# Audio tower on eight cores: each block of samples as one host-made transfer, and another order for the first two gram products

## Chip, cores and metric

The kernel runs on all 8 cores of one Trainium2 chip. Every core works on its own share of the positions, with no traffic between cores. The metric is device time in microseconds of the slowest core; the median of three runs is used.

## What is computed

```
h = x[:, None, :]                       # (8, 1, 120000)
for w, g, b, s in seven layers:         # strides 5, 2, 2, 2, 2, 2, 2; taps 10, 3, 3, 3, 3, 2, 2; 128 channels
    h = conv1d(h, w, s)
    h = layernorm over channels(h) * g + b
    h = gelu(h)
h = layernorm(h) @ proj_w + proj_b      # (8, 374, 192)
h = h + attention(layernorm(h))         # 12 heads over batch entries, two kinds of scores
h = h + mixture_of_experts(layernorm(h))
```

Only the first layer reads the samples `x`, with 10 taps and stride 5.

## The kernel before, in words

Each core has 48 positions for each of the 8 batch entries. Its convolution tower runs in 6 steps (`STEPS`); a step takes 4096 columns of layer 0 and, one or more steps behind, the columns of layers 1 to 5 that follow from them. After the tower comes the part with projection, attention and experts, on the same engines.

**Layer 0.** The samples of one step (a block, numbered g = -1 to 4) lie in SBUF as `windows`: 80 partitions (2 halves x 10 taps x 4 chunks) by 512 columns of f32. Two buffers `X[0]`, `X[1]` take turns. The norm of layer 0 isn't taken from its output but from the samples: with the centred weights' Gram matrix, masked to equal chunks (`gram`), the variance is a quadratic form. For each block this takes, in order:

- `gram_z` (PE, L553): the gram product, two f32 passes of 80x512 into a PSUM bank (`gram_bank`, for block 0 the bank that the program calls `Y`)
- `gram_q` (DVE, L831): multiplies it with the windows into `window_products`
- `gram_v` (PE, L558): sums over the chunks, eight small passes of 8 columns
- `gram_rsqrt` (DVE, L794 to L802, then the spreading copy L842 into `window_scales`)
- `gram_r` (PE, L565): turns the spread roots, four transposes
- `gram_scale` (DVE, L858, L860, L862): scales the windows, then writes them as a high and a low f16 half, `windows_high_low`. SP copies these into `windows_stacked` (L486), from which the later layer 0 matmuls (L659) read; the first four units of the opening (L652, L653, L655) read `windows_high_low` straight.

**The opening** is an order written out by hand on each engine. PE: idle products "loads" (L532, which only keep PE's clock up), a transpose of the centred first weights (L538), "expanded", the Gram matrix (L541), "masked", `gram_z(-1)`, "products", `gram_v(-1)`, `gram_z(0)`, "roots", `gram_r(-1)`, "scaled", then it waits for the stacked weights, and goes on with layer 0 units 0 and 1, `gram_v(0)`, units 2, 3 and 4, `gram_r(0)` and the first convolution of layer 1 (`conv(G0, 1, 0, 2)`, matmuls of L615). DVE: row sums (L827) as soon as the rows constants are in, `gram_q(-1)`, means of the first weights, `gram_rsqrt(-1)`, `gram_q(0)`, `gram_scale(-1)`, centring and splitting of the layer 1 weights (L948, L952, L953), `gram_rsqrt(0)`. GpSimd makes `w_stacked` (L1183) from the rows constants after the row sums. `START_FILL` holds the numbers of idle products of 128x512 f16.

**Transfers.** In the opening SP issues the small constants, half of block -1, the rows constants, the layer 1 weights, block 0 and the other convolution weights; ACT issues the lasting constants (identity and gains, needed by the first transpose) and the other half of block -1. A block is four issues: the host gives the samples as a matrix of 5 rows, and each issue takes five rows by 2048 samples into 20 partitions of 2 KB.

```python
for j in halves:
    for k5 in range(2):
        p = j * 40 + k5 * 20
        start = (g + 1) * STEP0 + j * 2048 + k5
        src = d["x5"][:, start:start + 2048]
        eng.dma_start(X[k][p:p + 20, :], src.rearrange("k (q n) -> k q n", q=QUAD)).then_inc(x_in[k], 16)
```

In step n SP stacks the second half of block n - 1, loads block n + 1, then weights for the later part, then stacks the first half of block n.

Of the kernel before, what the change touches and what calls it, by code (L numbers as in the profile page):

```python
# [20 lines left out]
CORES = 8  # L21
# [5 lines left out]
STEP0 = 4096  # L27
# [5 lines left out]
QUAD, HALF = 4, 2  # L33
COLS = 512
XROWS = HALF * TAPS[0] * QUAD
SROWS = 3 * TAPS[0] * QUAD
X_LEN = STEP0 * (STEPS + 2) + 8

FRONT_SIZES = {"mask": XROWS, "chunk_sum": 8, "w0": CH, "w0_rows": QUAD * CH, "take_high": 1}
FRONT_COLS = sum(FRONT_SIZES.values())  # L40
# [52 lines left out]
REST = TAPS[1] + TAPS[2]  # L93
SECOND_CENTRED_BEFORE, SECOND_HIGH_BEFORE, SECOND_LOW_BEFORE = (1, ("L0", 0)), (1, ("L0", 1)), (1, (G0, 0))
REST_HIGH_BEFORE = (2, ("L0", 0))
START_FILL = {"loads": 7, "expanded": 1, "masked": 4, "products": 2, "roots": 3, "scaled": 5}

EARLY_SPLITS = [(UNIT["L0", 1], 0), (UNIT["L0", 3], 0), (UNIT["L0", 4], 1)]
APART = {EARLY_SPLITS[0]: 3, EARLY_SPLITS[1]: 4}
# [126 lines left out]
def conv_tower(nc, d, keep):  # L226
# [3 lines left out]
    with ctx:  # L230
# [213 lines left out]
                                        act_cols(layer, 0, col, cols, s), ALU.subtract)  # L444
            ins.then_inc(done, 1)

        def load_windows_on(eng, g, halves=range(HALF)):
            k = (g + 1) % 2
            for j in halves:
                for k5 in range(2):  # L450
                    p = j * 40 + k5 * 20
                    start = (g + 1) * STEP0 + j * 2048 + k5
                    src = d["x5"][:, start:start + 2048]
                    eng.dma_start(X[k][p:p + 20, :], src.rearrange("k (q n) -> k q n", q=QUAD)).then_inc(x_in[k], 16)

        def x_loaded(g):

            return 64 * ((g + 1) // 2 + 1)

        def raw_pieces(w, srcs):  # L460

# [8 lines left out]
        @block.sync  # L470
        def _(sp):
            small = slice(0, FRONT["w0"].stop)
            rows = slice(FRONT["w0_rows"].start, FRONT_COLS)
            sp.dma_start(front[:, small], d["front"][:, small]).then_inc(consts_in, 16)

            def load_windows(g):
                load_windows_on(sp, g)

            def stack_windows(j, g):
                for part, row in ((0, 0), (0, 80), (1, 40)):  # L480

                    if row == 0:
                        sp.wait_ge(xhigh, g + 2)
                    if part == 1:
                        sp.wait_ge(xhl_done, g + 2)
                    sp.dma_start(S[row:row + 40, j, :], XHL[j * 40:j * 40 + 40, part, :]).then_inc(s_in[j], 16)  # L486

            load_windows_on(sp, -1, (0,))
            sp.dma_start(front[:, rows], d["front"][:, rows]).then_inc(rows_in, 16)
            taps = TAPS[1]  # L490
            sp.dma_start(W[:, 0:taps, :], d["wconv"][:, 0:taps, :]).then_inc(w1_in, 16)
            load_windows(0)
            sp.dma_start(W[:, taps:REST, :], d["wconv"][:, taps:REST, :]).then_inc(w2_in, 16)
            sp.dma_start(W[:, REST:, :], d["wconv"][:, REST:, :]).then_inc(w_in, 16)

            def step(n):
                if n <= GRAM_LAST + 1:
                    if n >= 1:
                        sp.wait_ge(e_ready, in_order(UNIT["L0", 7], n - 1))
                    stack_windows(1, n - 1)  # L500
                if n < GRAM_LAST:
                    sp.wait_ge(xn_done, n + 1)
                    load_windows(n + 1)
                for dst, src, done in later.get(n, []):
                    sp.dma_start(dst, src).then_inc(done, 16)
                if n <= GRAM_LAST:
                    sp.wait_ge(e_ready, in_order(UNIT["L0", 3], n))
                    stack_windows(0, n)


            everything = [(dst, src, join_in) for dst, src in loads[:JOIN_LOADS]]
            everything += [(dst, src, raw_in) for w, (srcs, _, _) in zip(raw, splits) for dst, src in raw_pieces(w, srcs)]
            everything += [(dst, src, later_in) for dst, src in loads[JOIN_LOADS:]]
            amount = [math.prod(src.shape) for _, src, _ in everything]
            later, loaded = {}, 0
            for load, size in zip(everything, amount):
                later.setdefault(1 + loaded * STEPS // sum(amount), []).append(load)
                loaded += size
            for n in range(STEPS + 1):
                step(n)  # L520
            for g in (GRAM_LAST - 1, GRAM_LAST):
                sp.wait_ge(x_in[(g + 1) % 2], x_loaded(g))
            for j in range(HALF):
                sp.wait_ge(s_in[j], stacked(j, GRAM_LAST))
            sp.wait_ge(later_in, 16 * (len(loads) - JOIN_LOADS))

        @block.tensor
        def _(pe):
            def start_busy(name):

                for _ in range(START_FILL[name]):
                    nc.tensor.matmul(Y[0][:, 0:4, :].rearrange("p t c -> p (t c)"), idle[:, 0:128], idle[:], start=True, stop=True)  # L532
# [36 lines left out]
            gram_z(-1)  # L569
            start_busy("products")  # L570
            gram_v(-1)
            gram_z(EARLY_GRAM)
            start_busy("roots")
            gram_r(-1)
            start_busy("scaled")

            pe.wait_ge(w0_stacked, 1)
# [227 lines left out]
        def _(dve):  # L805
# [153 lines left out]
            dve.wait_ge(w1_in, 16)  # L959
            chained(centre_mean(first))  # L960
            gram_rsqrt(-1)
            gram_q(EARLY_GRAM)
            gram_scale(-1)
            chained(centre(first))
            split_taps(first)
            gram_rsqrt(EARLY_GRAM)
# [101 lines left out]
        @block.scalar  # L1068
        def _(act):

            act.dma_start(lasting[:], d["lasting"]).then_inc(lasting_in, 16)
            load_windows_on(act, -1, (1,))
            act.wait_ge(probe_zero, 1)
            nc.scalar.activation(probe[:, 1:2], probe[:, 0:1], ACT.Gelu)
            act.wait_ge(row_link, 1)
# [992 lines left out]
def layout(inputs):  # L2068
    f = lambda name: np.asarray(inputs[name])
    span = POS_PAD * SAMPLES  # L2070
    x_all = np.zeros((BATCH, CORES * POS * SAMPLES + span), np.float32)
    x_all[:, :X_ALL] = f("x")
    x5 = []
    for c in range(CORES):
        x = np.zeros(5 * X_LEN, np.float32)
        start = c * POS * SAMPLES
        x[5:5 + BATCH * span] = x_all[:, start:start + span].reshape(-1)
        x5.append(np.ascontiguousarray(x.reshape(X_LEN, 5).T))
    t = "L0_tok_"
    w0t = np.ascontiguousarray(f(t + "conv_w0")[:, 0, :].T)  # L2080
    wconv = np.concatenate([f(f"{t}conv_w{l}").transpose(1, 2, 0) for l in range(1, 7)], axis=1)
    gb = np.stack([f(f"{t}ln_g{l}") for l in range(7)] + [f(t + "fln_g")] + [f(f"{t}ln_b{l}") for l in range(7)]
                  + [f(t + "fln_b")], axis=1)
    rows = np.arange(XROWS)
    chunk = rows // 40 * 4 + rows % 4
    front = np.zeros((128, FRONT_COLS), np.float32)
    front[:XROWS, FRONT["mask"]] = chunk[:, None] == chunk[None, :]
    front[:XROWS, FRONT["chunk_sum"]] = chunk[:, None] == np.arange(8)[None, :]
    front[:TAPS[0], FRONT["w0"]] = w0t

    w0_rows = np.zeros((3, TAPS[0], QUAD, QUAD, CH), np.float32)
    w0_rows[:, :, np.arange(QUAD), np.arange(QUAD)] = w0t[:, None]
    front[:SROWS, FRONT["w0_rows"]] = w0_rows.reshape(SROWS, QUAD * CH)
    front[2 * SROWS // 3:SROWS, FRONT["take_high"]] = -1.0
    out_bias = np.zeros((BROWS, 2 * D), np.float32)
    out_bias[[0, LOW_ROW]] = np.concatenate([f(t + "proj_b"), f("L0_attn_b_proj")])
    n = "L0_ffn_"
    both = lambda a, b, axes: np.concatenate([f(n + a), f(n + b)[None]], axis=0).transpose(axes)
    near_l = np.zeros((GPOS + 1, TOK), np.float32)
    near_r = np.zeros((GPOS + 1, NTOK), np.float32)  # L2100
    for j in range(GPOS):
        near_l[j, j::GPOS] = FAR
        near_r[j, j::GPOS] = 1.0
    near_l[GPOS], near_r[GPOS] = -FAR, 1.0

    place = np.arange(TOK)[:, None] % GPOS == np.arange(GPOS)[None, :]
    near_v = np.concatenate([place, np.where(place, 0.0, -VV_FAR)], axis=1).astype(np.float32)

    earlier = np.tril(np.ones((EXPERTS, EXPERTS), np.float32), -1).reshape(1, -1)
    made = {  # L2110
        "front": front, "wconv": wconv, "lasting": np.concatenate([np.eye(128, dtype=np.float32), gb], axis=1),
        "proj": f(t + "proj_w"), "proj_b": f(t + "proj_b")[None],
        "wqkv": f("L0_attn_w_qkv").T, "wo": f("L0_attn_w_proj").T, "out_bias": out_bias,
        "gate": f(n + "gate_weight").T, "gate_b": np.broadcast_to(f(n + "gate_bias")[None], (TOK, EXPERTS)),
        "w1": both("w1", "sw1", (2, 0, 1)), "w3": both("w3", "sw3", (2, 0, 1)), "w2": both("w2", "sw2", (2, 0, 1)),
        "slots": (np.arange(128)[:, None] // SLOT == np.arange(CHUNK)[None, :]).astype(np.float32),
        "near_l": near_l, "near_r": near_r, "near_v": near_v,
        "earlier": np.repeat(earlier, TOK, axis=0),
    }
    made = {k: np.ascontiguousarray(a) for k, a in made.items()}  # L2120
    return [{"x5": x5[c], **made} for c in range(CORES)]


# [15 lines left out]
```

## Time and profile before

| | |
|---|---|
| time, median of 3 runs | 256.91 us (256.78 to 257.26) |
| profiled execution, span of its slowest core (core 2) | 256.0 us |
| spans of the other seven cores | 253.2 to 254.1 us |
| mean granted TensorE clock, core 2 and the others | 0.967; 0.973 to 0.979 |
| PE, DVE, ACT, POOL busy on core 2 | 233.6, 205.9, 163.7, 141.8 us |

The profiled execution was taken with a span (first to last instruction on the core) of 256.0 us; the time measured for a run has, beside the span, what lies around it, and against the median of the runs that is 0.9 us. An engine's busy time is the sum of its instructions; granted clock 1.00 is 2.4 GHz for TensorE, 0.50 is 1.2 GHz. Times in the rows count from the span's start.

### The profile page before, as it was taken

The page shows a single profiled execution, that of the slowest core. Times are in us where ns is not written, and L with a number is a line of the kernel's source. Part 1 is how long each engine was busy: PE and PEld are TensorE (multiplying, and loading weights), DVE is VectorE, ACT ScalarE, POOL GpSimd, SP SyncE. Part 2 cuts the span into 40 slices and gives each one's busy share as a digit, 9 for nine tenths or more (in the row PEclk, how much of TensorE's full clock was granted, in tenths as well). Part 3 has the DMA queues.
Part 4 walks back from the last instruction along what each step waited for, and adds up shares of the span by engine and source line. Part 5 has one row for each costly group of instructions (what it writes and reads, how often), then busy time and mean ns, then how long its engine had stood idle before and what let it go on. Part 6 is the DMA issues. An engine that isn't in the chain of part 4 may idle for free. (4 is left out here: it accounts for less than half of the span.)

```text
span 256.0 us, 7081 instructions; the slowest of 8 cores (253.2 to 256.0 us)
## 1 busy us (share of the span) xinstructions
PE 233.6 (91%) x2663; PEld 180.1 (70%) x2663; DVE 205.9 (80%) x701; ACT 163.7 (64%) x309; POOL 141.8 (55%) x166
## 2 busy tenths in 40 slices
PE   8698989999899999999998999799998997979994
PEld 3246858987898999899977997464444674746663
DVE  2658988999897998899875998977568968867975
ACT  2108697499478949877895763558165697645440
POOL 3414779569848958786886744393970050003341
PEclk9869999999999999999999999999999998589999
DMA  4601140013014003001700000000000000000001
GB/s 108 175 8 41 46 136 2 32 45 118 16 35 123 23 22 115 1 3 41 213 3 4 4 3 0 3 1 0 0 3 0 3 1 1 4 3 0 0 3 46
DMA packets 7554, 8.86 MB, mean 35 GB/s; under 512 B 1909, under 2 KB 6208, under 8 KB 7520
## 3 DMA queue, kind: packets, MB, share of 16 engines
q1 hardware_dynamic: 7326, 8.25, 11.1%
q8 instruction: 21, 0.34, 0.6%
q10 hardware_dynamic: 194, 0.16, 0.4%
q14 instruction: 13, 0.11, 0.1%
HBM read 6.76 MB, written 0.29 MB: 28 GB/s over the span
## 5 line engine op out<-in xcount | busy, mean ns | idle before, releaser
L443 POOL TENSOR_TENSOR act<-gelu,act 128x512 f16<-128x512 f32 (+2 forms) x91 | 94.8, 1050 | 44.0 <-ACT act L407 33.1
L615 PE MATMUL Y<-conv_w_high,act 128*128 128x128 f16 x1104 | 103.9, 219 | 4.5 <-POOL act L443 3.6
L615 PE MATMUL Y<-conv_w_low,act 128*128 128x128 f16 x552 | 95.9, 219 | 0.0
L615 PEld LDWEIGHTS Y<-conv_w_high,act 128*128 128x128 f16 x1104 | 87.4, 98 | 9.0 <-POOL act L443 5.7
L1091 ACT ACTIVATE gelu<-E,ident_and_gains,gain_scaled 128x512 f32<-128x512 f32 (+2 forms) x91 | 68.2, 756 | 39.6 <-PE E L659 20.3
L615 PEld LDWEIGHTS Y<-conv_w_low,act 128*128 128x128 f16 x552 | 54.1, 98 | 4.1 <-issue 0.7
L407 ACT ACTIVATE act<-gelu 128x512 f16<-128x512 f32 (+2 forms) x81 | 48.8, 610 | 0.8 <-POOL act L435 0.6
L877 DVE BATCH_NORM_STATS2 stats<-Y 128x6 f32<-128x256 f32 x96 | 36.4, 419 | 6.1 <-PE Y L615 5.7
L637 PE MATMUL E<-ident_and_gains,scaled 128*128 128x128 f32 x186 | 28.7, 276 | 2.8 <-DVE scaled L893 2.2
L893 DVE TENSOR_TENSOR scaled<-Y,rsqrt_g 128x512 f32<-128x512 f32 (+3 forms) x49 | 30.6, 658 | 0.8
L2010 POOL TENSOR_TENSOR hidden_low<-hidden,hidden_high 128x384 f16<-128x384 f32 x9 | 8.4, 931 | 34.5 <-ACT hidden_high L1729 34.5
L637 PEld LDWEIGHTS E<-ident_and_gains,scaled 128*128 128x128 f32 x186 | 20.5, 141 | 7.3 <-DVE scaled L893 4.7
L659 PE MATMUL E<-windows_stacked,w_stacked 120*128 120x512 f16 x44 | 16.8, 381 | 0.8 <-ACT gelu L1091 0.8
L665 PE MATMUL Y<-conv_w_high 128*128 128x512 f16 (+1 forms) x64 | 14.7, 369 | 0.0
L1091 ACT ACTIVATE E<-E,ident_and_gains,gain_scaled 128x512 f32<-128x512 f32 (+2 forms) x9 | 5.1, 595 | 11.8 <-PE E L637 11.8
L1729 ACT ACTIVATE hidden_high<-hidden 128x384 f16<-128x384 f32 x9 | 4.7, 523 | 9.5 <-DVE hidden L1925 9.5
L532 PE MATMUL Y<-idle_work 128*128 128x512 f16 x22 | 9.7, 587 | 1.2 <-DVE idle_work L814 1.2
L665 PEld LDWEIGHTS Y<-conv_w_high 128*128 128x128 f16 x64 | 6.1, 99 | 5.7 <-issue 0.5
L1389 PE MATMUL bank<-conv_w_high 128*128 128x512 f16 x40 | 9.8, 385 | 0.0
L2000 POOL TENSOR_TENSOR values_and_one<-values_as_they_come,attn_scale 128x576 f32<-128x576 f32 x1 | 1.1, 1146 | 13.3 <-DVE values_normed_halves L1848 13.3
L1934 DVE SCALAR_TENSOR_TENSOR resid<-bank,cw,resid 128x192 f32<-128x192 f32 x24 | 8.3, 410 | 0.2
L1858 DVE TENSOR_TENSOR weights_turned_low<-bank,weights_turned_high 128x336 f16<-128x336 f32 x12 | 5.9, 504 | 2.6 <-ACT bank L1694 2.6
(425 smaller groups left out, 439.8 us busy)
## 6 DMA issues: line engine op xcount, KB each, us to landing
windows_stacked<-windows_high_low SPq DMA_DIRECT2D x33, 40.0 KB
raw<-in_w SPq DMA_DIRECT2D x6, 192.0 KB, 2.6
raw<-in_w SPq DMA_DIRECT2D x12, 96.0 KB, 2.7
windows<-in_x SPq DMA_DIRECT2D x22, 40.0 KB
raw<-in_w SPq DMA_DIRECT2D x3, 288.0 KB, 3.3
conv_w<-in_wconv SPq DMA_DIRECT2D x1, 640.0 KB, 6.0
conv_w<-in_wconv SPq DMA_DIRECT2D x2, 192.0 KB, 5.0
w_qkv<-in_wqkv SPq DMA_DIRECT2D x1, 288.0 KB
```

Source lines behind the costliest of these rows:

```text
L407: ins = nc.scalar.activation(dst, src, ACT.Copy)
L443: ins = ops.tensor_tensor(act_cols(layer, 1, col, cols, s), gelu_place(u, n)[:, c:c + cols], act_cols(layer, 0, col, cols, s), ALU.subtract)
L532: nc.tensor.matmul(Y[0][:, 0:4, :].rearrange("p t c -> p (t c)"), idle[:, 0:128], idle[:], start=True, stop=True)
L615: last = nc.tensor.matmul(Y[YPAIR[g]][:, n, :], src[:, part, c:c + 255:2], wt_part[:, w + tap, :], start=(k == 0), stop=(k == 3 * taps - 1))
L637: last = nc.tensor.transpose(E[bank_of(u, n)][:, t * 128:t * 128 + 128], T[YPAIR[g]][:, place, :], ident[:])
L659: nc.tensor.matmul(E[bank_of(u, n)][:], W0P[:, c % 4, :], S[:, c // 4, :], start=True, stop=True)\
L665: nc.tensor.matmul(dst, WH[:, 0, :], WH[:, 0:tiles, :].rearrange("p t c -> p (t c)"), start=True, stop=True)
L877: made = nc.vector.bn_stats(stats[:, p, :], pair)
L893: nc.vector.tensor_tensor(T[YPAIR[g]][:, p, :], Y[YPAIR[g]][:, p, :], group_root[g][5][:, p].unsqueeze(2).to_broadcast([128, len(places), ...
L1091: ins = nc.scalar.activation(gelu_place(u, n)[:, c:c + cols], E[bank_of(u, n)][:, c:c + cols], ACT.Gelu, scale=gain_s[:, layer:layer + 1], ...
L1389: nc.tensor.matmul(B[7][:], WH[:, 0, :], WH[:, 0:COLS // CH, :].rearrange("p t c -> p (t c)"), start=True, stop=True)
L2010: nc.gpsimd.tensor_tensor(UL[:, n, :], U[n % 2][:], UH[:, n, :], ALU.subtract).then_inc(S["hid_low"], 1)
```

## The change

The host lays the samples of each step out as one block of 80 rows by 512, in the order of the partitions, so that a block is one transfer. Block -1 goes wholly to ACT's queue, ahead of the lasting constants. On PE `gram_z(0)` moves behind `gram_r(-1)`, on DVE `gram_q(0)` behind `gram_scale(-1)`. The numbers of idle products change. Nothing of the computation changes.

```diff
-START_FILL = {"loads": 7, "expanded": 1, "masked": 4, "products": 2, "roots": 3, "scaled": 5}
+START_FILL = {"loads": 6, "expanded": 1, "masked": 2, "products": 2, "roots": 5, "scaled": 1}
...
-        def load_windows_on(eng, g, halves=range(HALF)):
-            k = (g + 1) % 2
-            for j in halves:
-                for k5 in range(2):
-                    p = j * 40 + k5 * 20
-                    start = (g + 1) * STEP0 + j * 2048 + k5
-                    src = d["x5"][:, start:start + 2048]
-                    eng.dma_start(X[k][p:p + 20, :], src.rearrange("k (q n) -> k q n", q=QUAD)).then_inc(x_in[k], 16)
+        def load_windows_on(eng, g):
+            eng.dma_start(X[(g + 1) % 2][:], d["windows"][g + 1]).then_inc(x_in[(g + 1) % 2], 16)
...
-            return 64 * ((g + 1) // 2 + 1)
+            return 16 * ((g + 1) // 2 + 1)
...
-            load_windows_on(sp, -1, (0,))
             sp.dma_start(front[:, rows], d["front"][:, rows]).then_inc(rows_in, 16)
...
             gram_v(-1)
-            gram_z(EARLY_GRAM)
             start_busy("roots")
             gram_r(-1)
+            gram_z(EARLY_GRAM)
             start_busy("scaled")
...
             gram_rsqrt(-1)
+            gram_scale(-1)
             gram_q(EARLY_GRAM)
-            gram_scale(-1)
             chained(centre(first))
...
+            load_windows_on(act, -1)
             act.dma_start(lasting[:], d["lasting"]).then_inc(lasting_in, 16)
-            load_windows_on(act, -1, (1,))
...
+    at = 5 * (np.arange(STEPS)[:, None, None] * STEP0 + chunk[:, None] * COLS + np.arange(COLS)) + (rows % 40 // 4)[:, None]
+    windows = []
     for c in range(CORES):
...
-        x5.append(np.ascontiguousarray(x.reshape(X_LEN, 5).T))
+        windows.append(x[at])
```

## Rows read from the trace of the kernel before

**Rows 1.** Cores view: span and mean granted clock of a core.
```profile
core 0: 253.3 us, clock 0.977
core 1: 253.2 us, clock 0.979
core 2: 256.0 us, clock 0.967
```

**Rows 2.** Timeline of PE on cores 0, 1 and 2 in turn: first layer-1 matmul.
```profile
19.96 0.31 PE L615 MATMUL Y<-conv_w_high,act 128*128 128x128 f16 x1
...
20.56 0.31 PE L615 MATMUL Y<-conv_w_high,act 128*128 128x128 f16 x1
...
22.99 0.22 PE L615 MATMUL Y<-conv_w_high,act 128*128 128x128 f16 x1
```

**Rows 3.** Timeline of PE on core 2: start, duration, instruction, count, idle before.
```profile
4.29 0.28 PE L538 MATMUL gram_bank<-ident_and_gains,w_centred 10*128 10x10 f32 x1
...
5.25 1.89 PE L532 MATMUL Y<-idle_work 128*128 128x512 f16 x4
...
7.36 1.06 PE L553 MATMUL gram_bank<-windows,gram 80*80 80x512 f32 x2 [0.21 <-DMA windows<-in_x]
...
9.20 1.06 PE L558 MATMUL gram_bank<-front_constants,window_products 80*128 80x8 f32 x8 [0.36 <-DVE window_products L831]
...
11.93 2.00 PE L553 MATMUL Y<-windows,gram 80*80 80x512 f32 x2 [1.67 <-DMA windows<-in_x]
...
15.00 1.06 PE L565 MATMUL gram_bank<-ident_and_gains,window_scales 128*80 128x128 f32 x4
...
17.66 0.38 PE L652 MATMUL E<-windows_high_low,w_first_high 80*128 80x512 f16 x1
```

**Rows 4.** Timeline of DVE on core 2 in the opening.
```profile
5.49 0.24 DVE L825 TENSOR_TENSOR gram<-gram_bank,front_constants 80x80 f32<-80x80 f32 x1 [0.64 <-PE gram_bank L541]
...
7.67 0.69 DVE L827 TENSOR_REDUCE w_rows_sum<-front_constants 120x4 f32<-120x512 f32 x1 [1.94 <-DMA front_constants<-in_front]
...
12.19 0.49 DVE L842 COPY window_scales<-gram_bank 128x320 f32<-128x320 f32 x1
...
16.10 0.70 DVE L858 TENSOR_TENSOR gram_bank<-gram_bank,windows 80x512 f32<-80x512 f32 x1 [1.45 <-PE gram_bank L565]
...
19.14 0.56 DVE L953 TENSOR_TENSOR conv_w_low<-conv_w,conv_w_high 128x384 f16<-128x384 f32 x1
...
20.16 0.20 DVE L794 TENSOR_SCALAR Y<-Y 128x32 f32<-128x32 f32 x1 [0.47 <-PE Y L558]
```

**Rows 5.** Windows view, core 2: granted clock is the third number from the end.
```profile
10.00:11.00 1.00, 0.26 (x3) 0.17 (x2) 0.56 (x3) 1.00 (x3) 0.42 (x1) 0.70 0.73 215
...
17.00:18.00 1.00, 1.00 (x5) 0.28 (x3) 0.97 (x2) 0.00 (x0) 0.00 (x0) 0.89 0.00 0
```

**Rows 6.** Timeline of PE on core 0: second gram product, turning, first layer-0 matmul.
```profile
10.06 1.09 PE L553 MATMUL Y<-windows,gram 80*80 80x512 f32 x2 [0.28 <-DMA windows<-in_x]
...
12.26 0.64 PE L565 MATMUL gram_bank<-ident_and_gains,window_scales 128*80 128x128 f32 x4 [0.47 <-DVE window_scales L842]
...
14.50 0.38 PE L652 MATMUL E<-windows_high_low,w_first_high 80*128 80x512 f16 x1 [0.52 <-DVE windows_high_low L860]
```

**Rows 7.** Timeline, core 2: issues on SP's and ACT's queues in the opening.
```profile
0.75 0.42 ACTq L1071 DMA_DIRECT2D ident_and_gains<-in_lasting  x1
...
2.95 0.44 SPq L489 DMA_DIRECT2D front_constants<-in_front  x1
...
4.18 3.02 SPq L454 DMA_DIRECT2D windows<-in_x  x4
```

**Rows 8.** Tile view of the windows, core 2: idle time of engines until they came.
```profile
  DMA windows<-in_x: 3.6, 3
```

**Rows 9.** The page's DMA issues: count, size of one, time from issue to landing.
```profile
raw<-in_w SPq DMA_DIRECT2D x6, 192.0 KB, 2.6
```

**Rows 10.** Timeline of GpSimd on core 2: the last step of the stacked weights.
```profile
12.92 1.15 POOL L1183 TENSOR_TENSOR w_stacked<-front_constants,w_rows_high 120x512 f16<-120x512 f32 x1
```

More of the change, by code:

```diff
@@ L36 @@
 SROWS = 3 * TAPS[0] * QUAD
-X_LEN = STEP0 * (STEPS + 2) + 8
 FRONT_SIZES = {"mask": XROWS, "chunk_sum": 8, "w0": CH, "w0_rows": QUAD * CH, "take_high": 1}
@@ L2072, in layout @@
     x_all[:, :X_ALL] = f("x")
-    x5 = []
+    rows = np.arange(XROWS)
+    chunk = rows // 40 * 4 + rows % 4
+    at = 5 * (np.arange(STEPS)[:, None, None] * STEP0 + chunk[:, None] * COLS + np.arange(COLS)) + (rows % 40 // 4)[:, None]
+    windows = []
     for c in range(CORES):
-        x = np.zeros(5 * X_LEN, np.float32)
+        x = np.zeros(5 * (STEP0 * STEPS + 2), np.float32)
         start = c * POS * SAMPLES
         x[5:5 + BATCH * span] = x_all[:, start:start + span].reshape(-1)
-        x5.append(np.ascontiguousarray(x.reshape(X_LEN, 5).T))
+        windows.append(x[at])
     t = "L0_tok_"
@@ L2083, in layout @@
                   + [f(t + "fln_b")], axis=1)
-    rows = np.arange(XROWS)
-    chunk = rows // 40 * 4 + rows % 4
     front = np.zeros((128, FRONT_COLS), np.float32)
@@ L2120, in layout @@
     made = {k: np.ascontiguousarray(a) for k, a in made.items()}
-    return [{"x5": x5[c], **made} for c in range(CORES)]
+    return [{"windows": windows[c], **made} for c in range(CORES)]
 def kernel(**inputs):
```

## The prediction, made before the changed kernel was run

> **What bounds the kernel now.** I read the spans of the eight cores first [rows 1]: core 2 ends at 256.0 us, cores 0 and 1 at 253.3 and 253.2. The metric is the slowest core, so the question is what core 2 does that these don't. The first layer-1 convolution on each core [rows 2] answers it: 22.99 us on core 2, 19.96 and 20.56 on cores 0 and 1. Span less that start is 233.0, 233.3 and 232.6. Whatever the opening loses or saves reaches the end one for one, within 0.35 us, and core 2 lost its 2 us before 23 us (its first convolution is 3.0 us behind core 0's, its end 2.7). So the opening decides, and it is a chain of waits, not a full engine.
>
> That chain on core 2, in order: the gram product of the first block starts at 7.36 after a wait for windows [rows 3]; DVE multiplies it, PE sums (9.20), DVE takes the roots and spreads them, ready at 12.19 + 0.49 = 12.68 [rows 4]. The turning of these roots, which needs nothing more, starts only at 15.00 [rows 3]: in front of it PE's program has the next block's gram product, which waits 1.67 us for its windows until 11.93 and takes 2.00 us, and three idle products. Then DVE scales (16.10), and layer 0 begins at 17.66. Between 10 and 11 us the granted clock fell to 0.50, that is 1.2 GHz, after PE had done small sum products of 8 columns and stood idle, and it came back between 17 and 18, after idle products without a gap [rows 5]. On core 0 the same gram product came at 10.06 with 1.09 us, the turning at 12.26 and layer 0 at 14.50 [rows 6]: a turning on time and 2.4 GHz are what core 2 lacks.
>
> **The change part by part.** The durations are of the profiled execution, 256.0 us on core 2; the median shown is 256.91 us, 0.9 us more, and I carry that 0.9 over unchanged.
>
> *Transfers.* A block of windows took four issues, 3.02 us of SP's queue for the second block [rows 7]; now it is one. The nearest single issues are 0.44 us (the rows constants) [rows 7] and 0.76 (one of the four old window issues); I take 0.45, so SP loses some 2.6 us per block. In the steps this is worth nothing: an engine sat idle for windows three times in all, 3.6 us [rows 8], and these are the waits before 7.36 and 11.93 [rows 3], so behind the opening none. What hides the later transfers is a whole step. In the opening ACT issues the whole first block at 0.75 and the lasting constants after it, at 1.2 instead of 0.75. Landing of the block is bounded by 2.6 us (six weight pieces of 192 KB) [rows 9] and by the rows constants, issued at 2.95 and waited for until 7.67, 4.7 us [rows 4, 7]: it is there between 3.4 and 5.5, ahead of its first use. The rows constants are issued at 1.2 rather than 2.95, there by 5.9 at worst. The second block is issued at some 2.3; even if it takes the 7.75 us that lay between the start of its old issues (4.18) and its end (11.93), it is there at 10.1. In core 2 the old window transfers came last at both gram products [rows 3]. The Trainium skill (DMA: Bandwidth & Descriptors, section on why a DMA increments its semaphore by 16) says that a copy runs on as many engines as divides the slowest dimension of both sides; that makes 5 for the old pieces and 16 for the block. By that rule the block lands nearer the early bound, and the sum would be the same, since even the late bound is hidden.
>
> *The first gram product.* The mask is applied by 5.49 + 0.24 = 5.73 [rows 4]. Two idle products of 0.43 us (four took 1.89, with overlap) instead of four, from 5.25, end PE's filling at 6.1. So the product starts at 6.1 and not 7.36. It took 1.06 us at 7.36 and the second one 2.00 at the halved clock [rows 3]; the idle products before it were still at 0.43, which is 1.2 GHz, so part of it will be slow: I take 1.5, and it ends at 7.6 instead of 8.42, a gain of 0.8 (bounds 0.3 and 1.3). DVE must have finished the sums of the rows constants, which began at 7.67 when these had landed [rows 4] and is over before its multiplication; now it begins at 5.9 at worst, 1.8 earlier, and needs under 0.9: hidden. One idle product less at the start costs nothing: the transpose behind it waits for DVE and the lasting constants anyway. The roots are spread at 12.68 - 0.8 = 11.9.
>
> *The turning, ahead of the second gram product.* It starts at 11.9, not 15.00; at 1.2 GHz it takes 1.06 [rows 3], so DVE scales from 13.0 instead of 16.10. The high half is made 1.4 later (two passes of 0.7), 14.4, the low half at 15.1. What is late next is PE: the second gram product, once hidden beside DVE's roots, now stands between turning and layer 0: 2.00 us at 1.2 GHz from 12.9, then one idle product of 0.43, and layer 0 at about 15.2 against 17.66. At 2.4 GHz it is 1.06 [rows 3] and half of 0.43, before DVE is ready, and free. GpSimd's stacked weights (done 12.92 + 1.15 = 14.07) [rows 10] follow the row sums and come 1.8 earlier, 12.3: hidden.
>
> *DVE's order.* The multiplication of the second product (about 0.7, as the scaling of the same shape at 16.10 [rows 4]) now stands behind the scaling and pushes centring and splitting of the first weights, which ended at 19.14 + 0.56 = 19.70 [rows 4]. Their consumers are the next roots on DVE and the first convolution. On core 2 scaling ends at 15.1, multiplication 15.8, split 17.4; the next roots start 2.5 us behind layer 0, as before (17.66 and 20.16) [rows 3, 4], at 17.7. Hidden there, by 0.3; at full clock it costs about 0.35. Roots, turning and first convolution follow as before, 22.99 - 20.16 = 2.8 [rows 2, 4]: 20.5.
>
> *Sum.* With everything at 1.2 GHz from 10 us on, the first convolution is at 20.5. The same walk at 2.4 GHz: product 6.1 to 7.2, roots spread 11.35, turning done 12.05, high half 13.5, split 16.45, first convolution 19.3; against core 0's 19.96 a gain of only 0.65. Which clock a core has differs from core to core [rows 5, 6], and the slowest of eight lies near the slow end; as some slow ones will get the clock back before layer 0 ends, I take 20.3. With 233.0 behind it the span is 253.3, 2.7 less; plus 0.9 it is **254.2 us**. The two walks give 253.2 and 254.4, with 0.35 of scatter on either side.
>
> **The rivals.** *A, the forecast*: 0.70, its own range 253.2 to 255.0. For it: three cores tie the end to the first convolution; the turning waited 2.3 us for nothing that it needs.
>
> *B, all cores at full clock*: five idle products now lie between sum products and turning, where PE stood idle from 10.26 to 11.93. Then 19.3 + 233.0 + 0.9 = 253.2 or a little less. Against it: 1.3 us of idle PE stay, and the clock fell on a similar pattern. 0.09.
>
> *C, the lasting constants are late*: behind a 160 KB block on ACT's queue they land between 1.2 + 2.6 = 3.8 and 1.2 + 4.7 = 5.9, while the first transpose ran at 4.29 [rows 3] and its successors hang on it. At the late end all moves by 1.6: 254.2 + 1.6 = 255.8. 0.10.
>
> *D, the gain is eaten by the clock*: 17 idle products stand where 22 stood, four fewer just before layer 0. If PE stays at 1.2 GHz through layer 0, each of its products takes twice as long: product 6.1 to 8.1, spread 12.4, second product done 15.5, layer 0 from 15.9, two units of three matmuls at 0.43 each, sums, roots and turning: first convolution at 22.9, no change, 256.9. 0.06.
>
> *E, slower*: D, and the low clock lasts on into the convolutions. The place is the stretch behind the first convolution, where PE is the full engine; the price is half of every microsecond there. It decides once the clock is down beyond 23 us; as an estimate, a stretch of 3.4 us more, half of core 2's stay at 0.50 from about 10.4 to 17.2 [rows 5], costs 1.7: 258.6. Against it: on core 0 the matmuls of the first convolution already run at half speed (0.31 for 0.22) [rows 2] and the core ended 0.3 later than the rule of 233.0. The Trainium skill (TensorE: Matmul & The Clock Gate, Part 1) says that the throttled state is the default and activity lifts it, which speaks against taking idle products away. By it alone, D or E would hold. 0.05.
>
> **How the numbers follow.** A, B and C are faster: 0.89. D is the same: 0.06. E is slower: 0.05. A measurement of this kernel tells about 0.2% from no change, 0.5 us. The range leaves out D, E and the late end of C at the top: 255.5; at the bottom it takes in B's 253.2 less part of the scatter: 253.0.
>
> **What would show each step.** In the changed kernel, no gram product waits for windows; the first starts near 6.1; the turning starts within 0.1 us of the spread roots, at 11.3 to 12.0, and before the second gram product; layer 0 starts at 13.5 to 15.2 on every core; the first convolution at 19.3 to 20.5; span less that start stays 233.0. The spread among the cores' spans shrinks from 2.8 to about 1.2 us. Wrong it would be if the transpose slid past 5 us (C), if the granted clock were 0.50 through layer 0 on some core (D, E), or if the last difference rose above 233.5, which would mean that something other than the opening sets the end.

## The result, and the profile after

The changed kernel takes 261.01 us (median of four executions, 260.36 to 261.27) against 256.85 of before (the three of above and a fourth, of 255.80). The ratio on record is 1.0132, 95% interval 1.0084 to 1.0179; the two medians alone give 1.016. The ratio leaves out the execution of 261.27 us, which was a slow one, with the cores of one die at a lower clock than those of the other. Forecast were 254.2 us, and 253.0 to 255.5 as the range. The change makes the kernel slower, by more than the scatter though by less than 2%, and the time lies clearly outside the range.

The cores view of the changed kernel, of an execution that took 260.36 us:

```profile
core 0: 255.4 us, clock 0.980
core 1: 253.0 us, clock 0.980
core 2: 257.7 us, clock 0.954
core 3: 254.7 us, clock 0.980
core 4: 258.4 us, clock 0.980
core 5: 256.8 us, clock 0.973
core 6: 257.2 us, clock 0.960
core 7: 257.0 us, clock 0.973
```

The best core, 253.0, is no better than the best of before (253.2), and the others are spread over 5.4 us where [rows 1] and the table of before showed 2.8. The execution's time is 2.0 us above its largest span (1.9 to 2.1 in every later kernel, 1.8 to 2.2 in other executions of before); the 0.9 us that I carried over compared a span with the median of other executions.

The timeline of PE on core 4, the slowest, answers to [rows 2, 3] (the line numbers are those of the changed kernel: L524 is the idle products, L530 the transpose, L545 is the gram product, L550 the sum products, L557 the turning, L644 layer 0, L607 the first convolution):

```profile
5.06 0.27 PE L530 MATMUL gram_bank<-ident_and_gains,w_centred 10*128 10x10 f32 x1 [1.13 <-DMA ident_and_gains<-in_lasting]
...
6.87 1.92 PE L545 MATMUL gram_bank<-windows,gram 80*80 80x512 f32 x2
...
9.56 1.88 PE L550 MATMUL gram_bank<-front_constants,window_products 80*128 80x8 f32 x8
11.29 2.29 PE L524 MATMUL Y<-idle_work 128*128 128x512 f16 x5
13.92 1.08 PE L557 MATMUL gram_bank<-ident_and_gains,window_scales 128*80 128x128 f32 x4 [0.33 <-DVE window_scales L834]
14.79 1.91 PE L545 MATMUL Y<-windows,gram 80*80 80x512 f32 x2
...
16.92 0.63 PE L644 MATMUL E<-windows_high_low,w_first_high 80*128 80x512 f16 x1
...
24.84 0.31 PE L607 MATMUL Y<-conv_w_high,act 128*128 128x128 f16 x1
```

Every duration is that of 1.2 GHz: 1.92 for a gram product that took 1.06 in [rows 3], 1.88 for sum products of 1.06, 0.63 for a layer 0 matmul of 0.38. No PE instruction of this core before 25 us has the duration of 2.4 GHz. It stood idle for 1.13 us before the transpose, which [rows 3] show at 4.29 without a wait. The order does what was meant: no gram product waits for windows, and the turning follows the roots.

The queues on core 4, answering to [rows 7], show why the transpose is late, and DVE's first row when the small constants came:

```profile
0.74 0.42 ACTq L447 DMA_DIRECT2D windows<-in_windows  x1
...
1.19 0.44 ACTq L1064 DMA_DIRECT2D ident_and_gains<-in_lasting  x1
...
4.05 0.27 DVE L808 TENSOR_REDUCE w_sum<-front_constants 10x1 f32<-10x128 f32 x1 [2.91 <-DMA front_constants<-in_front]
```

The small constants are there at 4.05; before, DVE could start on them between 3.04 and 3.18 on all eight cores. They were issued at 0.74 both times, but now the 160 KB block is issued in the same moment and the rows constants at 1.19 instead of 2.95; no run tells these two apart. The lasting constants behind the block let the transpose run only between 4.99 and 6.15.

PE on core 1, the fastest:

```profile
5.74 0.22 PE L530 MATMUL gram_bank<-ident_and_gains,w_centred 10*128 10x10 f32 x1 [1.80 <-DMA ident_and_gains<-in_lasting]
...
7.00 1.09 PE L545 MATMUL gram_bank<-windows,gram 80*80 80x512 f32 x2
...
14.63 0.38 PE L644 MATMUL E<-windows_high_low,w_first_high 80*128 80x512 f16 x1 [0.52 <-DVE windows_high_low L852]
...
20.00 0.22 PE L607 MATMUL Y<-conv_w_high,act 128*128 128x128 f16 x1
```

Its transpose is later than core 4's by 0.7 us, yet its convolutions begin 4.8 us earlier, and its gram product already runs at 2.4 GHz (1.09 us). Between these two cores the clock costs more than the late constants. What makes the one core get its clock after a wait of 1.80 us and the other not after 1.13, no run shows.

### The profile page after: what moved, and what is told of

Its sections match the earlier page's. It is cut to its first block and busy times, and to the rows that moved or that the text cites. A ratio compares the mean times of both kernels' runs of the same rounds, so it can differ in the third digit from the quotient of the medians.

```text
span 258.4 us, 7053 instructions; the slowest of 8 cores (253.0 to 258.4 us)
## 1 busy us (share of the span) xinstructions
PE 237.9 (92%) x2658; PEld 183.3 (71%) x2658; DVE 207.0 (80%) x701; ACT 164.0 (63%) x309; POOL 141.8 (55%) x166
## 5 line engine op out<-in xcount | busy, mean ns | idle before, releaser
L607 PE MATMUL Y<-conv_w_high,act 128*128 128x128 f16 x1104 | 104.8, 220 | 4.2 <-POOL act L442 3.6
L607 PE MATMUL Y<-conv_w_low,act 128*128 128x128 f16 x552 | 96.8, 220 | 0.0
L607 PEld LDWEIGHTS Y<-conv_w_high,act 128*128 128x128 f16 x1104 | 88.1, 99 | 8.3 <-POOL act L442 5.7
L607 PEld LDWEIGHTS Y<-conv_w_low,act 128*128 128x128 f16 x552 | 54.4, 99 | 4.3 <-issue 0.7
L524 PE MATMUL Y<-idle_work 128*128 128x512 f16 x17 | 8.4, 628 | 1.2 <-DVE idle_work L806 1.2
```

The source lines that it names most:

```text
L607: last = nc.tensor.matmul(Y[YPAIR[g]][:, n, :], src[:, part, c:c + 255:2], wt_part[:, w + tap, :], start=(k == 0), stop=(k == 3 * taps - 1))
```

## The experiments

The first four kernels undo or do one part each. Theory M: the transfers make the constants late. Theory R: the order and the idle products do it. The ratios below are to the kernel before, which took 257.4 to 257.5 us beside these kernels, 0.6 us more than beside the changed one. The expectations are in plain microseconds; where one of their numbers is met or missed by less than 0.6 us, the ratio decides.

**e1, the transfers alone.**

```diff
-START_FILL = {"loads": 6, "expanded": 1, "masked": 2, "products": 2, "roots": 5, "scaled": 1}
+START_FILL = {"loads": 7, "expanded": 1, "masked": 4, "products": 2, "roots": 3, "scaled": 5}
...
+            gram_z(EARLY_GRAM)
             start_busy("roots")
             gram_r(-1)
-            gram_z(EARLY_GRAM)
```
(and `gram_q(EARLY_GRAM)` ahead of `gram_scale(-1)` again)

> The changed kernel's transfers (one block, block -1 on ACT's queue ahead of the lasting constants, rows constants early), with the order and the idle products of before. Theory M (the transfers make the constants late, PE stands idle before the first transpose and gets its clock late): transpose at 5.0 to 6.2 us as in the changed kernel, 258.5 to 261 us. Theory R (the order and fewer idle products do it): transpose may be late, but the time is within 1 us of before, 256 to 257.5.

1.0068 (1.0039 to 1.0098), 259.37 us: within M's numbers, and half of the change's loss. The transpose runs at 5.00 to 6.58. PE on core 0:

```profile
5.94 0.27 PE L530 MATMUL gram_bank<-ident_and_gains,w_centred 10*128 10x10 f32 x1 [1.58 <-DMA ident_and_gains<-in_lasting]
...
8.60 1.91 PE L545 MATMUL gram_bank<-windows,gram 80*80 80x512 f32 x2
```

Six of the eight cores have their first product at 1.28 us or more, where no core of before was above 1.11. It doesn't follow from the wait alone: cores 5 and 7 waited 1.61 and 1.43 us for the same DMA and have it at 1.02. The second sum products take 0.95 on all cores: with five idle products ahead of layer 0 the clock is back by then.

**e2, the order alone**, in the kernel before.

```diff
-            gram_z(EARLY_GRAM)
             start_busy("roots")
             gram_r(-1)
+            gram_z(EARLY_GRAM)
...
+            gram_scale(-1)
             gram_q(EARLY_GRAM)
-            gram_scale(-1)
```

> The kernel before with only the second gram product moved behind the turning on PE and DVE; old transfers, old idle products. Theory M: transpose at 4.3 and the clock up by 7.3 as before; the gain that the prediction saw in the order appears, 254.5 to 256. Theory R: the second gram product on the path costs, 257.5 to 260.

1.0015 (0.9985 to 1.0045), 257.99 us: the microseconds lie in R's numbers, but before took 257.48 beside it, and the interval holds no change, so it shows neither M's gain nor R's loss. The turning comes at 12.07 to 12.75, within 0.1 us of the roots on all cores, as forecast, but PE on core 4 shows what follows it:

```profile
12.70 1.08 PE L565 MATMUL gram_bank<-ident_and_gains,window_scales 128*80 128x128 f32 x4 [1.22 <-DVE window_scales L842]
13.57 1.92 PE L553 MATMUL Y<-windows,gram 80*80 80x512 f32 x2
15.28 2.09 PE L532 MATMUL Y<-idle_work 128*128 128x512 f16 x5
```

At 1.2 GHz the second product and five idle products stand before layer 0, which starts at 17.20, though the turning started 2.3 us sooner than in [rows 3].

**e3, the idle products alone**, in the kernel before.

```diff
-START_FILL = {"loads": 7, "expanded": 1, "masked": 4, "products": 2, "roots": 3, "scaled": 5}
+START_FILL = {"loads": 6, "expanded": 1, "masked": 2, "products": 2, "roots": 5, "scaled": 1}
```

> The kernel before with only the changed numbers of idle products (17 for 22). Theory M: a small loss, since PE is idle for 0.4 us before the transpose and for 0.9 before the first gram product: 257 to 258.5. Theory R: most of the change's loss, 259 to 261.

1.0149 (1.0096 to 1.0201), 261.42 us: above R's numbers, as much as the whole change, and M falls as the only cause. Its small constants come as before, and its first gram product starts at 6.45 to 7.33 us, against 6.67 to 7.36. PE on core 5, the slowest:

```profile
9.51 1.87 PE L558 MATMUL gram_bank<-front_constants,window_products 80*128 80x8 f32 x8
11.23 1.97 PE L553 MATMUL Y<-windows,gram 80*80 80x512 f32 x2
13.00 2.34 PE L532 MATMUL Y<-idle_work 128*128 128x512 f16 x5
15.13 1.06 PE L565 MATMUL gram_bank<-ident_and_gains,window_scales 128*80 128x128 f32 x4
...
25.67 0.31 PE L615 MATMUL Y<-conv_w_high,act 128*128 128x128 f16 x1
```

Part of this loss is of another kind. The new numbers put five idle products for three ahead of the turning; in the old order these stand on the path. The turning runs 1.3 us behind the roots on every core, which are spread at 13.80 on this one. In the changed kernel, where the turning waits for the roots, they are off the path.

**e4, lasting constants ahead of the block**, in the changed kernel.

```diff
+            act.dma_start(lasting[:], d["lasting"]).then_inc(lasting_in, 16)
             load_windows_on(act, -1)
-            act.dma_start(lasting[:], d["lasting"]).then_inc(lasting_in, 16)
```

> The changed kernel with the lasting constants ahead of block -1 on ACT's queue. Theory M: they land before 4 us; the transpose then waits for the small constants and DVE, 4.8 to 5.0 on every core instead of 5.0 to 6.2; the slow cores lose less, 256 to 259. Theory R: 260 to 261.5, as the changed kernel.

1.0106 (1.0061 to 1.0151), 260.42 us: R's number. The transpose did move, to 4.17 to 4.72, and one core ends at 252.2, but another at 258.8, and the interval doesn't tell the kernel from the changed one. PE on that one, core 4:

```profile
4.54 0.24 PE L530 MATMUL gram_bank<-ident_and_gains,w_centred 10*128 10x10 f32 x1 [0.60 <-DVE w_centred L810]
...
7.21 1.97 PE L545 MATMUL gram_bank<-windows,gram 80*80 80x512 f32 x2 [0.69 <-DMA windows<-in_windows]
```

The block, issued at 1.18, now lands late on this core, and the clock is again the low one. On cores 2, 3 and 5 the first product and its sums do run at full speed (1.06 to 1.08), and the turning, after a wait of 1.4 to 2.4 us for the roots, doesn't (1.08).

So I formed theory N, before the next four kernels ran: the loss is TensorE's clock, which comes up late and is not held where idle products are missing or PE waits for a DMA.

**e5, the change with the idle products of before** (the diff of e3 turned round, on the changed kernel).

> The changed kernel with the 22 idle products of before: transfers and order changed, nothing else. Theory N, formed after the first four kernels (the loss is TensorE's clock, which comes late and falls where idle products are missing; the late constants add to it): 257.5 to 260, above the kernel with the order alone by what the late transpose costs, and below the changed kernel. Theory M (transfers alone): as the changed kernel, 260.5 to 261.5.

1.0110 (1.0063 to 1.0158), 260.25 us; N's upper number is missed by 0.25 us, and the interval doesn't tell it from the changed kernel. The old numbers are placed for the old order: three behind the sum products leave a gap there, and five before layer 0 stand on the path. Taking back the numbers alone doesn't repair the change.

**e6, ample idle products**, lasting constants first as in e4, 28 idle products in place of 17.

```diff
-START_FILL = {"loads": 6, "expanded": 1, "masked": 2, "products": 2, "roots": 5, "scaled": 1}
+START_FILL = {"loads": 8, "expanded": 2, "masked": 3, "products": 3, "roots": 9, "scaled": 3}
```

> The changed kernel with the lasting constants first on ACT's queue and 26 idle products placed so that PE has no gap: 8 before the transpose, 2, 3, 3, then 9 between the sum products and the turning, 3 before layer 0. Theory N: sum products at 1.06 and not 1.88 us on nearly all cores, layer 0 by 15, first convolution by 20.5, time 254 to 256.5. If the clock isn't the cause, the added products only delay: over 260.

(The 26 in that text is a miscount; the six numbers are as it lists them.) 0.9911 (0.9884 to 0.9939), 255.51 us: N's number, and 2.2% below the changed kernel by the ratios to before (0.9911/1.0132). From e4 it differs by the idle products alone, and that is worth 1.9% (0.9911/1.0106). PE on core 0:

```profile
7.25 1.02 PE L545 MATMUL gram_bank<-windows,gram 80*80 80x512 f32 x2
8.11 0.81 PE L524 MATMUL Y<-idle_work 128*128 128x512 f16 x3
9.05 1.06 PE L550 MATMUL gram_bank<-front_constants,window_products 80*128 80x8 f32 x8
9.96 2.10 PE L524 MATMUL Y<-idle_work 128*128 128x512 f16 x9
12.90 0.64 PE L557 MATMUL gram_bank<-ident_and_gains,window_scales 128*80 128x128 f32 x4 [0.83 <-DVE window_scales L834]
...
15.13 0.38 PE L644 MATMUL E<-windows_high_low,w_first_high 80*128 80x512 f16 x1
...
20.50 0.22 PE L607 MATMUL Y<-conv_w_high,act 128*128 128x128 f16 x1
```

On all eight cores sum products take 1.06, turning 0.64, the second gram product 1.02; the first convolution lies between 19.45 and 20.50, and no span is over 254.1. On cores 1, 3 and 7 the clock falls again just before that convolution (0.31 for 0.22).

**e7 and e8** take two of the three parts of e3, on the kernel before: e7 takes only "scaled" from 5 to 1, e8 only "loads" from 7 to 6 and "masked" from 4 to 2. The third part, "roots" from 3 to 5, has no kernel of its own.

```diff
-START_FILL = {"loads": 7, "expanded": 1, "masked": 4, "products": 2, "roots": 3, "scaled": 5}
+START_FILL = {"loads": 7, "expanded": 1, "masked": 4, "products": 2, "roots": 3, "scaled": 1}
```

> The kernel before with one idle product instead of five ahead of layer 0, nothing else. Theory N: the first clock rise is untouched (sum products 1.06), but cores that are at 1.2 GHz there stay so through layer 0: 258 to 260. If only the first rise counts: 256.5 to 257.8.

> The kernel before with six idle products for seven ahead of the transpose and two for four ahead of the first gram product, nothing else. Theory N: PE is idle for 0.5 us before the transpose and for 0.9 before the first product, several cores keep 1.2 GHz through the first sum products (1.88 for 1.06): 258 to 260.5. If the fewer products ahead of layer 0 are what matters: 256.5 to 257.8.

e7: 1.0085 (1.0057 to 1.0114), 259.57 us, N's number. e8: 1.0019 (0.9998 to 1.0040), 258.12 us, at the lower edge of N's in microseconds, but not told from no change by its ratio: N's number is not shown. In e8 the first sum products do slow down, to between 1.28 and 1.88 on all cores, but on every core the clock is back after the five idle products ahead of layer 0, and the next block's sum products take 0.95. PE on core 0 of e8:

```profile
10.02 1.87 PE L558 MATMUL gram_bank<-front_constants,window_products 80*128 80x8 f32 x8
...
15.65 1.82 PE L532 MATMUL Y<-idle_work 128*128 128x512 f16 x5
17.45 0.38 PE L652 MATMUL E<-windows_high_low,w_first_high 80*128 80x512 f16 x1
...
18.96 0.95 PE L558 MATMUL Y<-front_constants,window_products 80*128 80x8 f32 x8
```

In e7 PE on core 2 has sum products at full speed and layer 0 not:

```profile
8.79 1.06 PE L558 MATMUL gram_bank<-front_constants,window_products 80*128 80x8 f32 x8 [0.38 <-DVE window_products L831]
...
16.29 0.59 PE L652 MATMUL E<-windows_high_low,w_first_high 80*128 80x512 f16 x1 [1.18 <-DVE windows_high_low L860]
...
18.80 1.72 PE L558 MATMUL Y<-front_constants,window_products 80*128 80x8 f32 x8
```

The idle products before layer 0 are the dear ones: from there PE's sums, turning and convolutions are on the path. This holds in all traces of this case: in the four kernels with one idle product there (the change, e3, e4, e7) the next block's sum products take 1.45 us or more on 3, 4, 6 and 8 of the cores; in all others, with three or five, they take 0.95 on every core. e3 costs more than these two parts (1.49% against 0.85 and 0.19). The rest fits its third part: its turning follows the roots by 1.34 us, that of e8 by 0.48 on most cores, and the 0.86 between them is 0.3%. By the intervals alone, e3 could also equal the sum.

The last four ask what the transfers, the order and the queue are worth once the clock is up. e9, e11 and e12 start from e6, e10 from the kernel before.

**e9, old order** with 8, 2, 3, 3, 5 and 5 idle products.

> The kernel with ample idle products (255.5 us), with the old order: the second gram product ahead of the turning, 5 idle products behind it and 5 before layer 0, since the stretch behind the sum products can't be filled. If the order is worth something once the clock is up: the second gram product falls to 1.9 to 2.0 us on some cores and the turning waits behind it, 256.5 to 258. If the order is worth nothing: 255 to 256.

0.9930 (0.9905 to 0.9955), 256.05 us: between the two expectations. The second product takes 1.06 on every core, so it does not fall as expected. Beside e6 the order looks worth 0.2%, which the intervals don't settle.

**e10, old transfers** with the new order and 7, 2, 5, 3, 9 and 3 idle products on the kernel before.

> The kernel before with the new order and 29 idle products (7, 2, 5, 3, 9, 3), old transfers. If the one-block transfer is worth something once the clock is up: first gram product at 7.3 on all cores against 6.1 to 7.25, time 0.2 to 1 us above the 255.5 of the kernel with ample idle products, 255.7 to 256.5. If the transfers are worth nothing: 255.2 to 255.8. If the idle products aren't the cause of that kernel's gain: 257.5 to 258.5, as with the order alone.

0.9949 (0.9925 to 0.9973), 256.30 us, in the numbers for transfers that are worth something. First products at 7.02 to 7.64, against 6.11 to 7.25 in e6. More than half of e6's gain over before remains with the old transfers, 0.5 of 0.9%, so that part doesn't come from them; they may be worth 0.4%, but the intervals overlap.

**e11, the block ahead of the lasting constants again**, all else as e6.

> The kernel with ample idle products, with block -1 ahead of the lasting constants on ACT's queue as in the change. The transpose moves from 4.7 to between 5.0 and 6.2, PE is idle for up to 1.5 us before it, some cores get the clock later: 256.5 to 258.5. If the place in the queue doesn't matter: 255 to 256.

1.0054 (1.0015 to 1.0092), 258.63 us, just above the upper number. The eight idle products end at 4.54 on core 1, 2.25 us before the transpose can run:

```profile
6.79 0.22 PE L530 MATMUL gram_bank<-ident_and_gains,w_centred 10*128 10x10 f32 x1 [2.25 <-DMA ident_and_gains<-in_lasting]
...
8.80 1.91 PE L545 MATMUL gram_bank<-windows,gram 80*80 80x512 f32 x2
11.49 1.06 PE L550 MATMUL gram_bank<-front_constants,window_products 80*128 80x8 f32 x8
```

Two lines changed places on one queue cost 1.4% here (1.0054/0.9911). Part of it is the plain shift, 2.1 us of the transpose on this core (4.72 in e6), and part the clock: the first product takes 1.73 to 1.92 us on five cores, and all behind it runs at full speed. In the changed kernel the same swap was worth only 0.3% (e4), within the intervals; there the clock is lost before layer 0 as well.

**e12, trimmed**: e6 with 7 and 1 for 8 and 2 around the transpose.

> The kernel with ample idle products, with 7 for 8 before the transpose and 1 for 2 behind it: transpose at 4.3 to 4.7, first gram product some 0.5 to 0.8 us earlier. If the clock holds: 254.5 to 255.2. If two fewer already let it come late on some cores: 256 to 258.

0.9953 (0.9919 to 0.9987), 256.38 us. In the profiled execution it has the earliest convolutions of all, 18.92 to 20.03, and no span above 253.4, but its times reach further up, to 258.48; its median lies in the second expectation, 256 to 258, and its interval overlaps that of e6.

## Why the prediction was wrong, by its steps

**What bounds the kernel: right.** Span less the start of the first convolution is 232.9 to 233.8 on the eight cores of the changed kernel, and 232.4 to 233.9 in all twelve experiments. The opening decides, one for one; where it is above 233.2, the first convolution's matmuls took 0.31 or 0.32 us, that is, the core was at 1.2 GHz there.

**The idle products costed at nothing: the step that failed.** I wrote of one that it "costs nothing", counted two masked ones only as time saved, and did not cost the step from 5 to 1 before layer 0 at all, except in rival D. In their place the runs show a cost in TensorE's clock. With the order of the change and the lasting constants ahead of the block, going from 17 idle products to 28 gives 1.9% back (e4 to e6); in the kernel before, the step from 5 to 1 alone costs 0.85% (e7), and all new numbers together 1.49% (e3), of which the two more ahead of the turning are some 0.3% by plain length. The old numbers don't repair the change (e5). The traces of before had the sign of it: on five of its eight cores the turning already took 1.06 to 1.08 us, at half speed, and on all eight layer 0, behind five idle products, took 0.38, at full speed. The prediction compares cores 0, 1 and 2 only. The walk "with everything at 1.2 GHz" was not one, either: it took the sum products at 1.06, layer 0 to the next roots at 2.5 us and the rest at 2.8, from [rows 3, 4], all rows at 2.4 GHz. On core 4 of the changed kernel layer 0 starts 1.7 us behind my walk (16.92 for 15.2), the next roots start 4.3 us later instead of 2.5 (21.23), and roots to convolution take 3.6 instead of 2.8: 1.7 + 1.8 + 0.8 = 4.3, which is 24.84 less 20.5.

**The lasting constants: a rival, given 0.10, that held on all cores.** Its bounds for them, 3.8 to 5.9, were nearly right: the transpose ran at 4.99 to 6.15. What I priced was only the shift. That a PE idle before the transpose may also get its clock later was in no term; e11 against e6 shows 1.4% for shift and clock together. That the small constants come 0.9 us later was in no term either.

**Rivals D and E** describe what happened on cores 2, 4 and 6: layer 0 at 1.2 GHz for all or most of its units, and still so past 23 us. Even E's price, 258.6 us, was 2.4 short. Cores 5 and 7 end nearly as late, at 256.8 and 257.0, by C and a low clock up to the turning: transpose at 5.88 and 6.11, first product at 1.91, layer 0 at full speed from 17.4 and 17.6. D and E had 0.11 together. I gave no reason against D, and against E one core of before that lost its clock late [rows 2]. The five idle products behind the sum products, on which rival B rests, ended at 11.29 + 2.29 = 13.58 on core 4 and did not bring the clock up. Of the Trainium skill (TensorE: Matmul & The Clock Gate, Part 1) I cited that the throttled state is the default and activity lifts it; by that rule, taking idle products away can cost clock. The runs agree: e7 took away four and cost 0.85%, e6 added eleven to e4 and gained 1.9%.

**The order: right in mechanism, small in size.** The turning followed the roots within 0.1 us, as forecast. The 2.3 us it waited on core 2 of before came from a low clock and a late transfer together; on the seven other cores of before it was under 0.5 us. With the clock up, e6 and e9 put the order at 0.2%, not settled; at a low clock the second product (1.92) takes its place on the path.

**The transfers**: hidden in the steps, as forecast; in the opening e10 and e6 put them at 0.4%, not settled. The first block landed 3.3 to 3.7 us after its issue in the changed kernel, between the bounds of 2.6 and 4.7, and hidden. Where the lasting constants went first (e4), it took 3.9 to 5.9, past the late bound on four cores.

**The 0.9 us beside the span: mis-sized.** It is about 2.0 in every kernel. With it, the same sum gives 255.3 us, still inside the range.

What stays open is the split of the changed kernel's 1.32% between late constants and missing idle products, as the two don't add: either alone keeps the clock down on some cores, 0.68% (e1, transfers alone) and 1.49% (e3, idle products alone). What PE must do to hold the clock was only bracketed by the kernels above, not measured by itself.

## What to carry to other kernels

Idle matmuls in an opening are not slack: take some away, or let a DMA come later than they reach, and what stands behind may run at half speed. They aren't free either: five of them on the path at 1.2 GHz took 2.09 us (e2), so they belong where PE waits anyway. A walk through such a stretch needs every duration from rows of one clock. When a program's time is that of the slowest of eight cores, look at all of them: the change and e4 have cores as good as the best of before (253.2), at 253.0 and 252.2, and are slower because their worst are worse. A bigger transfer issued first can delay the small ones that the chain waits for: with the block first the transposes ran at 4.99 to 6.15 us, with the constants first at 4.17 to 4.72 (e4). Put those ahead of it, and then look at the bigger one, which comes later.

## What the runs showed of the hardware that was not expected

The mean granted clock doesn't show this loss: core 4 of the changed kernel has 0.980, more than core 2 of before, because the record reads 1.00 from the start until the clock first falls. So the prediction's sign for D and E, a granted clock of 0.50 through layer 0, does not appear on this core; the durations show it. This row of the windows view for core 4 (clock third from the end) covers a stretch in which matmuls of 512 columns begin 0.43 us apart:

```profile
22.00:23.00 1.00, 1.00 (x4) 0.31 (x3) 0.90 (x6) 0.47 (x1) 0.19 (x1) 1.00 0.00 0
```

With a transfer of 160 KB issued in the same moment on the other queue, and the 256.5 KB of rows constants 0.45 us later, DVE could start on the small constants of 108 KB at 3.9 to 4.3 us instead of 3.0 to 3.2; with the 72 KB constants first and the block 0.44 us later (e4) it was 3.3 to 3.8. And the block itself, issued at 1.18 in e4, held PE until 7.21 on core 4, 6.0 us for a transfer whose like takes 2.5 us at the median later in the same kernel.
